# A twelve-layer perceiver on eight cores: stationary expert weights, a rearranged similarity stage and other first loads

**Trace summary.** One profiled execution on the slowest core, in us unless ns is written; L12 is line 12 of the kernel. 1 busy time (PEld: TensorE's weight loads), 2 busy tenths in 40 slices (PEclk: granted clock), 3 DMA queues, 4 the chain that ended last, 5 costly groups with the idle time before them and its releaser, 6 DMA issues.

```text
span 310.5 us, 5004 instructions; the slowest of 8 cores (307.2 to 310.5 us)
## 1 busy us (share of the span) xinstructions
PE 287.6 (93%) x1906; PEld 196.2 (63%) x1906; DVE 156.6 (50%) x384; ACT 122.1 (39%) x299; POOL 33.4 (11%) x50
## 2 busy tenths in 40 slices
PE   6989899999999998999999998979999998999963
PEld 3665597995676535656556766756777785767521
DVE  2648722587753856511331233238972217716574
ACT  2178423226862713436422343414222428711321
POOL 1445930000003000000000000110000000001100
PEclk9999999999999999999999999999999999999996
DMA  6999952469101999589997958115899000000000
GB/s 151 299 316 314 289 177 71 117 127 268 37 0 36 322 257 346 206 226 267 330 302 239 331 177 262 42 41 148 237 276 278 26 2 1 2 0 0 2 1 17
DMA packets 18995, 50.77 MB, mean 164 GB/s; under 512 B 3032, under 2 KB 5052, under 8 KB 18364
## 3 DMA queue, kind: packets, MB, share of 16 engines
q1 hardware_dynamic: 18668, 50.10, 53.8%
q10 hardware_dynamic: 304, 0.36, 0.5%
HBM read 50.32 MB, written 0.13 MB: 162 GB/s over the span
## 4 chain that ended last, share of the span: by engine, by line
PE 75%; DVE 13%; issue 3%; ACT 3%; POOL 3%; DMA 1%; SPq 0%; DVEq 0%; ACTq 0%
PE PS L525 27%; PE PS L1559 8%; PE PS L2025 3%; PE PS L1158 3%; PE PS L954 3%; PE PS L1164 3%; PE PS L1088 2%; PE PS L1051 2%; PE PS L1144 2%; PE PS L1552 2%; PE PS L419 1%; PE PS L1399 1%; PE PS L1393 1%; DMA consts<-in_consts 1%; PE PS L736 1%
## 5 line engine op out<-in xcount | busy, mean ns | idle before, releaser
L525 PE MATMUL PS<-ring_stream,xnT 128*128 128x352 f32 (+1 forms) x136 | 51.9, 524 | 0.0
L525 PEld LDWEIGHTS PS<-ring_stream,xnT 128*128 128x128 f32 x136 | 25.3, 190 | 18.1 <-issue 11.8
L1559 PE MATMUL PS<-ring_stream,at_PT 128*128 128x256 f32 (+1 forms) x118 | 28.0, 379 | 0.0
L1677 DVE SCALAR_TENSOR_TENSOR f_h<-PS,f_p,f_sg 128x176 f32<-128x176 f32 (+1 forms) x24 | 11.7, 515 | 30.9 <-PE PS L525 30.7
L152 POOL TENSOR_TENSOR ln_rstd<-ln_var_eps,consts 128x1 f32<-128x1 f32 x11 | 6.1, 551 | 179.3 <-DVE ln_var_eps L133 174.4
L2025 PE MATMUL PS<-zeros 128*128 128x512 bf16 x74 | 22.2, 412 | 2.2 <-DVE zeros L2235 1.2
L1559 PEld LDWEIGHTS PS<-ring_stream,at_PT 128*128 128x128 f32 (+1 forms) x118 | 21.3, 190 | 2.3
L1596 ACT ACTIVATE f_sg<-PS 128x352 f32<-128x352 f32 (+1 forms) x17 | 9.0, 527 | 30.0 <-PE PS L525 26.2
L1603 ACT ACTIVATE at_PT<-PS 128x256 f32<-128x256 f32 (+1 forms) x17 | 8.2, 485 | 22.6 <-PE PS L1552 22.6
L1284 DVE TENSOR_REDUCE la_nmx<-PS 128x2 f32<-128x514 f32 x16 | 11.1, 691 | 11.4 <-PE PS L1088 11.4
L128 DVE BATCH_NORM_STATS2 ln_stats<-PS 128x6 f32<-128x256 f32 x9 | 3.9, 432 | 23.9 <-PE PS L1559 9.3
(11 more groups left out here) (336 smaller groups left out, 548.2 us busy)
## 6 DMA issues: line engine op xcount, KB each, us to landing
ring_stream<-in_f1stream SPq DMA_DIRECT2D x24, 512.0 KB, 7.5
ring_stream<-in_f2stream SPq DMA_DIRECT2D x18, 352.0 KB, 4.9
ring_stream<-in_x1wide SPq DMA_DIRECT2D x8, 448.0 KB, 3.9
ring_stream<-in_f2stream SPq DMA_DIRECT2D x9, 384.0 KB, 4.9
ring_fold<-in_x3down SPq DMA_DIRECT2D x8, 320.0 KB, 7.7
ring_wide<-in_x3wide SPq DMA_DIRECT2D x8, 320.0 KB, 6.8
ring_fold<-in_x3narrow SPq DMA_DIRECT2D x8, 288.0 KB, 9.4
ring_stream<-in_f0stream SPq DMA_DIRECT2D x4, 512.0 KB, 16.5
```

The source lines that it names most:

```text
L525: mm = pe.matmul(out, lhsT, rhs, start=(n == 0), stop=(n == len(pairs) - 1))
L1559: mm = pe.matmul(self.total, self.hT[0:cw, n % 2, i, :], w[0:cw, i * D:(i + 1) * D], start=False, stop=(n == self.N - 1 and i == len(self. ...
L1677: ins = v.scalar_tensor_tensor(out=h[:, at], in0=up[:, at], scalar=self.p[:, e:e + 1], in1=sg[:, at], op0=ALU.mult, op1=ALU.mult)
```

**Timings so far.**

- measured time, median of 3 runs: 311.45 us (lowest 311.37)
- the profiled execution: 312.27 us
- its span on the slowest core: 310.5 us (cores 307.2 to 310.5)
- TensorE matmuls: 287.6 us busy, 93% of the span
- TensorE weight loads (overlap matmuls): 196.2 us, 63%
- VectorE, ScalarE, GpSimd: 156.6, 122.1, 33.4 us
- DMA: 50.77 MB, mean 164 GB/s
- chain that ended last: TensorE 75%, VectorE 13%, ScalarE 3%, issue 3%, GpSimd 3%

**Reference program.**

```python
# layer 1, similarity and attention
xn = (x - mu) * rsqrt(var + LN_EPS) * gamma + beta
h = einsum('bsd,fd->bsf', xn, W1)
pair = relu(h[:, :, None, :] - h[:, None, :, :] + b1)
pair = relu(einsum('bijf,gf->bijg', pair, W2) + b2)
sim = einsum('bijg,og->bijo', pair, W3)[..., 0] + b3[0]
sim = sim.at[:, diag, diag].set(0.0)
_, top_idx = top_k(sim, 3)              # mask: 0 there, -inf elsewhere
qkv = einsum('bsd,ed->bse', xn, Wqkv) + bqkv   # 32 heads of 2, masked attention
# layer 1, experts
for e in range(n_exp):
    y = (silu(x @ gate_w[e].T) * (x @ up_w[e].T)) @ down_w[e].T
    out = out + y * w[:, e:e + 1]
# layer 2, experts: the same with w13, w2 and the combine weights of the top 6 of 16, then
out = out + _swiglu(x, sw13, sw2)
```

**Modification.** Experts: the weights of gate and up become the stationary operand, in blocks of 128 columns, and xnT is moved past them, so that the result is already transposed; the transposes, ScalarE's copy and the residual in PSUM go. VectorE multiplies silu(gate) by up straight into hT. The routing weight comes in after down: each expert's down product has a PSUM half bank, and VectorE adds it, times p, to X. With two experts in a group the 48 columns that each has beyond 128 are computed side by side, in 64 partitions each, and down takes them from there. Similarity: the third layer's weights are one block of 32 columns and write each batch to partitions of its own; the fourth batch's second layer stands ahead of the third layers of 1, 2 and 3; key and query biases are added while PSUM is read (the query copy moves from ScalarE to VectorE), and their halves are interleaved. Start: x0q is issued from SyncE's queue and x0v from ScalarE's, and the warm-up has 8 matmuls in place of 6; one idle-filling matmul in attention a1 goes.

```diff
--- before.py
+++ after.py
@@ -195,7 +195,7 @@
         self.g, self.r, self.group, self.NH, self.HD, self.w, self.kv = g, r, group, heads, hd, w, kv
         self.hmask, self.mask, self.bias = hmask, mask, bias or {}
         self.own = kv is None
-        self.idle = {0: (1, 0, 0), 1: (0, 1, 2)}.get(r, (3, 1, 1))
+        self.idle = {0: (1, 0, 0), 1: (0, 0, 2)}.get(r, (3, 1, 1))
         self.first, self.chain = 2 * r, 5 * r
         self.KR, self.KC = (P, 2) if self.own else (DC, 1)
         self.A = heads * hd
@@ -265,18 +265,16 @@
             return
         for m in range(self.FC):
             pairs = [(w["k"][0:self.KR, c, m * R:(m + 1) * R], self.key_rows(c)) for c in range(self.KC)]
-            if "k" in bias:
-                pairs.append((bias["k"][0:1, m * R:(m + 1) * R], g.ones[0:1, 0:P]))
             mm = accumulate(pe, g.PS[0:R, self.kbank, m * P:(m + 1) * P], pairs)
         mm.then_inc(s["keys"], 1)
 
     def halves_tensor(self, pe, name, bank):
 
         g, w = self.g, self.w[name]
-        for u in range(2):
-            pairs = [(w[:, c, :], g.xnT[:, c, u * 2 * S:(u + 1) * 2 * S]) for c in range(2)]
-            pairs.append((self.bias[name][0:1, :], g.ones[0:1, 0:2 * S]))
-            mm = accumulate(pe, g.PS[u * 64:(u + 1) * 64, bank, 0:2 * S], pairs)
+        for c in range(2):
+            for u in range(2):
+                mm = pe.matmul(g.PS[u * 64:(u + 1) * 64, bank, 0:2 * S], w[:, c, :], g.xnT[:, c, u * 2 * S:(u + 1) * 2 * S],
+                               start=(c == 0), stop=(c == 1))
         return mm
 
     def values_tensor(self, pe, halves=(0, 1)):
@@ -312,8 +310,6 @@
             return
         for m in range(self.FC):
             pairs = [(w["q"][:, c, m * R:(m + 1) * R], g.xnT[:, c, :]) for c in range(2)]
-            if "q" in bias:
-                pairs.append((bias["q"][0:1, m * R:(m + 1) * R], g.ones[0:1, 0:P]))
             mm = accumulate(pe, g.PS[0:R, 0, m * P:(m + 1) * P], pairs)
         mm.then_inc(self.s["queries"], 1)
 
@@ -429,10 +425,8 @@
             g.fill_scalar(a, self.group + ".start", "late")
         if self.r == 0:
             g.context.spread_context(a)
-        a.wait_ge(s["queries"], r + 1)
-        if self.late:
-            a.activation(self.qT, g.PS[:, self.qbank, 0:2 * S], ACT.Copy, scale=self.scale).then_inc(s["q_kept"], 1)
-        else:
+        if not self.late:
+            a.wait_ge(s["queries"], r + 1)
             a.activation(self.qT.rearrange("p f n -> p (f n)"), g.PS[0:R, 0, 0:FC * P], ACT.Copy,
                          scale=self.scale).then_inc(s["q_kept"], 1)
         if self.r == 0:
@@ -1347,7 +1341,7 @@
         self.g2 = [g.at_PT[:, 4 * u:4 * u + 4, :].rearrange("p c n -> p (c n)") for u in range(2)] + [g.at_Vbd[:, 512:1024]]
         self.hT = g.at_ao[:, 0:TOK]
         self.rows = g.at_sc[:, 0:512].rearrange("p (j i) -> p j i", i=16)
-        self.w3 = g.at_sc[:, 512:1024].rearrange("p (b r) -> p b r", b=BT)
+        self.w3 = g.at_sc[:, 512:512 + S]
         self.sim, self.left, self.top = g.at_aoT[:, 0, 0:S], g.at_aoT[:, 0, S:2 * S], g.at_aoT[:, 0, 2 * S:2 * S + 8]
         self.s = sems(g.nc, "s1", "residual h_product kept pairs relu middle middle_kept last ranked spread")
 
@@ -1358,9 +1352,8 @@
         p.wait_ge(s["residual"], 1)
         p.tensor_tensor(self.rs[:, :], self.ve[:, :], g.mhalf, ALU.pow).then_inc(s["residual"], 1)
         g.feed.wait(p, "s1")
-        p.tensor_copy(self.w3[:, :, :].rearrange("p b (r i) -> p (b r) i", i=16),
-                      g.w["s1w3"][:, :, :].rearrange("p b r -> p (b r)").unsqueeze(2).to_broadcast([P, 2 * BT * BT, 16])
-                      ).then_inc(s["spread"], 1)
+        p.tensor_copy(self.w3.rearrange("p (u i) -> p u i", u=2),
+                      g.w["s1vec"][:, 9:11].unsqueeze(2).to_broadcast([P, 2, 16])).then_inc(s["spread"], 1)
 
     def spread_key(self, eng, j):
         a1 = self.g.a1
@@ -1396,7 +1389,7 @@
 
         def third(b):
             pe.wait_ge(s["middle_kept"], b + 1)
-            pe.matmul(g.PS[:, 7, :], self.w3[:, b, :], self.g2[b % 3], start=(b == 0), stop=(b == BT - 1)).then_inc(s["last"], 1)
+            pe.matmul(g.PS[b * S:(b + 1) * S, 7, :], self.w3, self.g2[b % 3], start=True, stop=True).then_inc(s["last"], 1)
 
         g.a1.keys_tensor(pe)
         pe.wait_ge(s["kept"], 1)
@@ -1405,11 +1398,12 @@
         middle(0)
         pe.wait_ge(s["spread"], 1)
         middle(1)
-        for b in range(2, BT):
-            third(b - 2)
-            middle(b)
-        third(BT - 2)
-        third(BT - 1)
+        third(0)
+        middle(2)
+        middle(3)
+        third(1)
+        third(2)
+        third(3)
 
     def scalar(self, a):
         g, s, vec = self.g, self.s, self.g.w["s1vec"]
@@ -1422,7 +1416,7 @@
         a.wait_ge(s["h_product"], 1)
         a.activation(self.hT[:, :], g.PS[:, 0, 0:P], ACT.Copy).then_inc(s["kept"], 1)
         a.wait_ge(g.at["keys"], g.a1.r + 1)
-        a.activation(self.keys[:, :], g.PS[:, 5, 0:2 * S], ACT.Copy).then_inc(s["kept"], 1)
+        a.activation(self.keys[:, :], g.PS[:, 5, 0:2 * S], ACT.Identity, bias=vec[:, 7:8]).then_inc(s["kept"], 1)
 
         def relu1(b, ih):
             a.wait_ge(s["pairs"], 2 * b + ih + 1)
@@ -1477,6 +1471,9 @@
                     v.wait_ge(s["pairs"], 2 * b + 2 * ih + 1)
                     x = self.pair[b % 3][:, ih, :, :].rearrange("p j i -> p (j i)")
                     v.tensor_scalar(x, x, vec[:, 4:5], 0.0, ALU.add, ALU.max).then_inc(s["pairs"], 1)
+        v.wait_ge(g.at["queries"], g.a1.r + 1)
+        v.tensor_scalar(g.a1.qT, g.PS[:, g.a1.qbank, 0:2 * S], vec[:, 8:9], g.a1.scale, ALU.add,
+                        ALU.mult).then_inc(g.at["q_kept"], 1)
         v.wait_ge(s["kept"], 2)
         self.spread_key(v, 0)
         self.spread_key(v, 1).then_inc(g.at["k_spread"], 1)
@@ -1499,6 +1496,10 @@
         v.tensor_scalar(g.KM[:, :], left[:, :], self.TAKEN, NEG, ALU.not_equal, ALU.mult).then_inc(s["ranked"], 1)
 
 
+REST = 48
+SPLIT = [(0, P, 0, 0), (P, 64, 0, 1), (176, 64, 64, 1), (224, P, 0, 2)]
+
+
 class Experts:
 
 
@@ -1512,11 +1513,15 @@
         self.p = g.scratch(name + "_p", [P, E])
         self.mx, self.ex = g.scratch(name + "_mx", [P, 1]), g.scratch(name + "_ex", [P, E])
         self.cmp, self.eq = [g.scratch(name + n, [P, E, E]) for n in ("_cmp", "_eq")]
-        self.sg, self.h = [g.scratch(name + n, [P, 2, width]) for n in ("_sg", "_h")]
+        self.blocks = -(-width // P)
+        parts = [(i * P, P, 0, i) for i in range(self.blocks)] if spans == 1 else SPLIT
+        self.beside = [parts[:1], parts[1:3], parts[3:]] if spans == 2 else [[part] for part in parts]
+        self.sg = g.scratch(name + "_sg", [P, 2, self.blocks * P])
+        self.summed = 7 * r
         self.hT = g.at_PT[:, :, :].rearrange("p (u c) n -> p u c n", u=2)
         self.kept, self.total = g.adds, g.PS[:, 5, D:2 * D]
         g.adds += 1
-        g.total = self.total, (self.s["down"], base + groups), True
+        g.total = (g.X[:, :], (g.s["added"], g.adds), False)
         g.turn_bank = 4
 
     def book(self, first, end):
@@ -1541,32 +1546,36 @@
                 w = g.feed.take(pe, (self.name, part, n))
                 if n >= 2:
                     pe.wait_ge(s[read], k0 + n - 1)
-                accumulate(pe, g.PS[:, bank + n % 2, 0:W], [(g.xnT[:, c, :], w[:, c * W:(c + 1) * W]) for c in range(2)]
-                           ).then_inc(s[sem], 1)
+                for pair in self.beside:
+                    for c in range(2):
+                        for at, cw, row, i in pair:
+                            mm = pe.matmul(g.PS[row:row + cw, bank + n % 2, i * P:(i + 1) * P], w[:, c * W + at:c * W + at + cw],
+                                           g.xnT[:, c, :], start=(c == 0), stop=(c == 1))
+                mm.then_inc(s[sem], 1)
                 g.feed.free((self.name, part, n), s[sem], k0 + n + 1)
-
-        def turn(n):
-            pe.wait_ge(s["mult"], k0 + n + 1)
-            pe.wait_ge(s["kept"], k0 + n)
-            for i, (at, cw) in enumerate(self.chunks):
-                mm = pe.transpose(g.PS[0:cw, 4, i * P:(i + 1) * P], self.h[:, n % 2, at:at + cw], g.ident)
-            mm.then_inc(s["turned"], 1)
 
         def down(n):
             w = g.feed.take(pe, (self.name, 2, n))
-            pe.wait_ge(s["kept"], k0 + n + 1)
-            for i, (at, cw) in enumerate(self.chunks):
-                mm = pe.matmul(self.total, self.hT[0:cw, n % 2, i, :], w[0:cw, i * D:(i + 1) * D], start=False,
-                               stop=(n == self.N - 1 and i == len(self.chunks) - 1))
+            pe.wait_ge(s["mult"], k0 + n + 1)
+            if n >= 2:
+                pe.wait_ge(s["summed"], self.summed + self.spans * (n - 1))
+            if n == 0 and self.spans == 2:
+                pe.wait_ge(g.fold["kept"], g.folded)
+            h, out = self.hT[:, n % 2, :, :], [g.PS[:, bank + n % 2, D:2 * D] for bank in (4, 6)]
```

(111 more changed lines are left out.)

**Effect.** Run time went up by 2.6%.

The changed kernel took 320.49 us, the median of 4 runs (318.24 to 322.01). Its ratio to the kernel before, run on the same chip, is 1.026 (95% interval 1.020 to 1.032): slower by 2.6%, and outside the forecast range. The profiled execution has spans of 310.9 to 317.7 us.

What follows compares the result with a forecast made beforehand. TensorE, busy 93% of the span, was taken to bound the kernel where the change acts. Terms -2.2 - 0.5 + 3.1 = +0.4 us; leaning slightly below for possibly full pair overlap gave 310.6 us, range 306.5 to 314.5.

Steps and rivals of the forecast that it cites:

- +3.1 us: Second expert stage: nine groups about +3.4, less 0.4 for the residual and 0.5 for the opening wait, plus 0.6 at the end.
- The pairs of half blocks: Second expert stage, gate and up: 64-column pairs go partly side by side, 16 instructions at 0.074, 1.2 us or slightly less.
- +0.4 a group: Second expert stage, per group: gate and up +0.6, down about +0.1, transposes -0.32; nine groups about +3.4 us.
- The strongest way to a slower kernel: Second expert stage: pairs do not overlap, 0.12 an instruction, down loses 0.4 a group; adds 7 to 8 us; slower overall: 0.05.
- The first expert stage: Gate and up +0.41 us a group against transposes -0.44; residual -0.4, multiply-add on VectorE at the end +0.6; sum 0.
- The similarity stage: Keys and queries free ScalarE and TensorE earlier, narrower third layer out of the way; last product near 110.3: about -2.2 us.
- The start: Start of the kernel: the first loads and the longer warm-up save about 0.5 us.

**Why the prediction was wrong.**

The prediction was 310.6 us (306.5 to 314.5), no change beyond 2%; the kernel took 320.5 us, 2.6% slower. Two things made the outcome: the second expert stage is 8.5 us longer on every core, where +3.1 us was forecast, and on some cores TensorE's clock falls to half near 114 us, which was not forecast at all. With the second expert stage alone put back, the kernel took 307.3 us, 1.4% less than before the change. With five filling matmuls added in the attention before the first experts, and nothing else, it took 315.1 us, 5.4 us less than the changed kernel.

**The pairs of half blocks: the step that failed.** The prediction gave gate and up of the second expert stage 3.0 us and down about 1.4, from a row of eight instructions with 64-column weights (0.59 us); its own terms, 1.9 and 1.2 us, come to 3.1. Nothing was set aside for going from full blocks to half blocks and back. Measured: 3.35 and 1.69 us. The pairs do what was hoped: both halves run at once. The timeline of the changed kernel's core 0 shows four half loads within 0.20 us, and two down products of 48 rows that start together:

```profile
221.17 0.19 PEld L1552 LDWEIGHTS PS<-xnT,ring_stream 128*128 128x128 f32 x1
221.48 0.20 PEld L1552 LDWEIGHTS PS<-xnT,ring_stream 128*64 128x64 f32 x4
...
222.07 0.19 PEld L1552 LDWEIGHTS PS<-xnT,ring_stream 128*128 128x128 f32 x1 [0.17 <-issue]
...
219.78 0.48 PE L1569 MATMUL PS<-ring_stream,at_PT 48*128 48x256 f32 x1
219.78 0.48 PE L1570 MATMUL PS<-ring_stream,at_PT 48*128 48x256 f32 x1
...
220.41 0.30 PEld L1571 LDWEIGHTS PS<-ring_stream,at_PT 128*128 128x128 f32 x2 [0.33 <-issue]
```

What was missing are the passages, the changes between full and half blocks. Full loads follow each other every 0.112 us, hidden behind the matmuls; the first half load comes 0.31 us after the last full one, and the first full load after a pair waits 0.17 us (0.33 in down) for nothing that the profile names. The first load on either side of a change of block size is not hidden. The Trainium skill, TensorEngine Tiling (Array Packing), section Key Properties, says: "Changing tiling mode (not just tile) drains the TensorE". The trace agrees, with the 0.17 and 0.33 us above. A group makes six such passages. With the order of blocks changed so that the pairs of gate and up are neighbours, four passages remained, the same 32 instructions took 3.00 us, and the stage went from 49.78 to 46.67 us: 0.35 us a group for two passages, 0.17 each. Down pays two more: its 8 instructions fill 6 slots of 0.213 us, 1.28 us, and take 1.69. Six passages are thus 0.35 + 0.35 + 0.41 = 1.1 us a group (the share of the second pair of gate and up is taken equal to the first, an estimate). The period would be 3.94 us without them, just that of before (3.99). Nine groups make the loss, +1.05 us each but the last; the forecast had it at +0.4 a group.

**Side by side against not at all.** The strongest way to a slower kernel that the prediction named, pairs that do not overlap, reached the right side and nearly the right size (318 us), by the wrong mechanism, and by a wrong sum: 16 instructions at 0.12 in place of 0.074 us and 0.4 us in down are 1.1 us a group, 10 us in nine and not 7 to 8. That the total came near is luck, since part of the measured loss is the clock. With all half blocks replaced by full ones a group takes 5.30 us in place of 5.04. So pairing is a small gain even with its passages; the loss is against the old form, which moved 352 columns past 4 stationary tiles and knew no passages.

**The first expert stage: right mechanism, term mis-sized.** The forecast took 0.12 us for an instruction with full weights and 128 columns, from a row of 32 in 3.84 us, and came to a sum of 0. Measured are 32 in 3.57 us, 0.112 each, and -2.3 us for the stage (52.57 to 50.27). The row that was used holds its own beginning and end, and inside it the instructions also start 0.112 us apart; dividing the whole by 32 charged each of them with a part of the two ends. The error of 0.27 us a group makes 2.2 of the 2.3 us.

**The similarity stage: the saving right, its effect on the clock missed.** The forecast -2.2 us was -2.28 (26.35 to 24.07) wherever the clock held. But in the profiled execution four of the eight cores did not hold it. On core 2 of the changed kernel the granted clock was 1.00 up to 112 us, 0.67 in the next 4, 0.50 from 116 to 130, while TensorE counted as busy for 3.67 of 4 and 13.31 of 14 us. The two stages took 26.14 and 54.93 us there in place of 24.07 and 50.27, a loss of 6.7 us; the three others lost 2.2 to 5.4. That the rearrangement causes it is shown from both sides. With the old similarity stage no core fell (none of 32 core records, 15 of 32 with the change), every core was 2.3 us slower in that stage, and the kernel was 2.7 us faster, 317.8 us. With the new stage and filling matmuls ahead of the mask, the transposes and the weighing, 2 of 72 fell and the kernel took 315.1 us. (A core record counts as fallen here when its mean clock is below 0.985.) The work that went had been full-width matmuls of the third layer, bias matmuls and one filler; what stayed between 107 and 118 us are for the most part matmuls that use few columns of the array or move few columns. Which of these pieces lets the clock fall stays open. The Trainium skill, TensorE: Matmul & The Clock Gate, section HAM oscillation, ties such falls to gaps in which TensorE waits for DMA. Here the rows show no such gap before the fall, and the measurement decides: from 105 us to the fall near 113 core 2's TensorE was idle for at most 0.33 us at a time, ended by VectorE or ScalarE and not by a DMA.

**The start: forecast -0.5, not shown.** In the two profiled executions compared first, the first attention was 1.5 us shorter in the median, with one core 5 us longer. With the start put back it was as short as with the change (14.8 us). The difference lies in when TensorE begins to run at full speed on each core, and no share of it is shown to be the change's.

**The sum.** For a core that keeps its clock: -2.3 - 2.3 + 8.5 = +3.9 us, which alone ends at 315.4 us, above the forecast range. The fastest core of each execution shows it: 306.1 to 307.4 us in most executions of the kernel before, 310.0 to 313.0 with the change. The remaining 5 us or so of the chip's loss lie in the spread between cores, seen only because the chip waits for its slowest: a core whose clock fell near 114 us lost up to 6.7 us, and in the profiled execution the very slowest, 317.7 us, was one with a late start (21.2 us for the first attention) and no such fall. How the 5 us divide between the two is not separated; the filling matmuls gave back 5.4, with a first attention of 14.1 to 15.1 us on all cores of the traced execution.

**What to carry to other kernels.**

Packing small matmuls side by side pays by the row, not by the piece: each change between full and partial tiles costs about 0.17 us here, so put all pieces of one shape next to each other, and count the passages before the slots saved. Take the rate of an instruction from the spacing inside a row, not from the row's length divided by its count. When work is taken from TensorE in a stage that already waits on others, look at the granted clock of all cores afterwards; filling matmuls in the waits can be worth many times their own time (0.25 us in the stage for 5.4 us of the chip's time here).

**What the hardware showed that was not expected.**

- Half clock came to core 2 while its TensorE counted as busy for 3.67 of 4 us, and stayed 17 us, into the dense gate and up matmuls of the first experts (0.50 from 116 to 130 us).
- Weights of 64 columns in the two halves of the array load and run together: in a pair on core 0, two loads start at 221.48 us and four are done within 0.20 us.
- Behind the fall of the clock the transfers went down: core 2 had a DMA share of 1.02 from 112 to 116 us and 0.28 in the 14 us behind it (0.85 there with the filling matmuls), where SyncE's queue waited 24.7 us at a stretch for gate and up to free a buffer of the ring.
